# The layer norms of two middle layers move from VectorE to ScalarE, and their group norm is folded into two residual additions

## The edit

All four norm applications of both halves go from DVE to ACT, as x * rstd + (-mean * rstd) in one activation, as layer 0 already does. POOL's root makes the additional vector `shift` = -mean * rstd. The step `yn` is gone: `x2` is one DVE instruction with a scale, x = y * g_a + x, and g_b is added in `x3`, the addition after the feed-forward block. POOL and PE now wait for the applications on ACT. All due times of `c` from T on are new, and so are `D_AT` and the places of d's first loads and splits.

```diff
-    def root(self, pool):
+    def root(self, pool, shifted=False):
         pool.tensor_scalar(self.var[:], self.mv[:, :, 1], EPS, None, ALU.add)
         pool.drain()
-        return pool.tensor_tensor(self.rstd[:], self.var[:], self.power[:], ALU.pow)
+        if shifted:
+            pool.tensor_scalar(self.shift[:], self.mv[:, :, 0], -1.0, None, ALU.mult)
+        i = pool.tensor_tensor(self.rstd[:], self.var[:], self.power[:], ALU.pow)
+        if shifted:
+            pool.drain()
+            i = pool.tensor_tensor(self.shift[:], self.shift[:], self.rstd[:], ALU.mult)
+        return i
...
+    def apply_by_scalar(self, act, out, x, j):
+        return act.activation(out, x, ACT.Identity, bias=self.shift[:, j:j + 1], scale=self.rstd[:, j:j + 1])
...
# the thread normal(t, k, name, *free) of vector(dve) moves to scalar(act) with the same waits
+                    act_s[t].done(norm[t].apply_by_scalar(act, xn[t][:, j % 2], x[t][j], j), (name, j))
-                    act_s[t].done(act.activation(bank(t, j), bank(t, j), ACT.Identity, bias=g_b[t][:, j:j + 1], scale=g_a[t][:, j:j + 1]), ("yn", j))
...
-                    waits(dve, t, ("act", "yn", j), ("pool", "xc", j))
-                    dve_s[t].done(dve.tensor_tensor(x[t][j], bank(t, j), x[t][j], ALU.add), ("x2", j))
+                    waits(dve, t, ("pe", "y2", j), ("pool", "xc", j))
+                    dve_s[t].done(dve.scalar_tensor_tensor(x[t][j], bank(t, j), g_a[t][:, j:j + 1], x[t][j], ALU.mult, ALU.add), ("x2", j))
...
-                    dve_s[t].done(dve.tensor_tensor(x[t][j], bank(t, j), x[t][j], ALU.add), ("x3", j))
+                    dve_s[t].done(dve.scalar_tensor_tensor(x[t][j], bank(t, j), g_b[t][:, j:j + 1], x[t][j], ALU.add, ALU.add), ("x3", j))
```

The due times that matter most, before and after:

```diff
-        ("pe", "t1"): (5, 7.2, 9.4, 11.6, 43.22, 44.04, 45.11, 51.91),
-        ("pe", "t3"): (85.2, 86.02, 87.85, 88.67, 117.92, 119.44, 120.96, 122.48),
-        ("pe", "out"): (161.34, 164.24, 171.04, 173.94, 184.91, 187.53, 189.73, 191.93),
-        ("pe", "down"): (112.14, 123.23, 134.03, 153.54, 145.33, 157.44, 167.14, 179.59),
+        ("pe", "t1"): (5, 7.2, 9.4, 11.6, 40.04, 41.54, 43.04, 47.46),
+        ("pe", "t3"): (82.05, 82.87, 83.69, 88.41, 117.93, 119.45, 120.35, 123.97),
+        ("pe", "out"): (161.45, 164.35, 167.25, 170.15, 187.57, 189.77, 191.97, 194.17),
+        ("pe", "down"): (110.3, 120.97, 134.33, 154.55, 146.63, 158.45, 173.05, 182.7),
-        ("dve", "xn1"): (-3.5, -3.4, 5.15, 7.35, 36.41, 37.64, 44.29, 48.16),
-        ("dve", "xn2"): (50.18, 51.04, 54.19, 57.45, 82.88, 83.74, 88.76, 90.18),
-        ("dve", "xn3"): (84.4, 85.2, 86.02, 87.48, 116.82, 118.1, 119.38, 121.07),
-        ("dve", "xn4"): (180.61, 181.43, 183.41, 184.71, 199.44, 200.26, 204.59, 207.31),
+        ("act", "xn1"): (-0.3, -0.2, 6.3, 8.2, 35.91, 36.71, 40.86, 42.36),
+        ("act", "xn2"): (50.94, 51.74, 54.69, 57.34, 83.47, 85.83, 88.21, 90.19),
+        ("act", "xn3"): (81.25, 82.05, 82.87, 87.61, 117.13, 118.35, 119.55, 120.73),
+        ("act", "xn4"): (180.08, 181.28, 182.46, 183.64, 200.99, 201.79, 204.55, 208.21),
-        ("dve", "st2"): (37.03, 41.06, 43.02, 45.59, 70.21, 73.14, 74.43, 79.09),
-        ("dve", "means"): (-6, 46.88, 81.79, 178.11, 22.72, 80.38, 113.35, 195.8),
+        ("dve", "st2"): (39.91, 43.08, 45.03, 47.18, 66.43, 69.65, 78.9, 79.71),
+        ("dve", "means"): (-6, 47.99, 78.3, 174.02, 32.88, 80.52, 113.77, 198.04),
-    D_AT = C_AT + 217.3
+    D_AT = C_AT + 219.5
-    D_LOADS = (-108.7, -60.6, -27.4)
-    D_SPLITS = [("w", 0, -104.4, -103.5), ("w", 1, -103.5, -100.8), ("w", 2, -102.7, -99.3), ("w", 3, -101.4, -97.8), ("w", 4, -98.4, -96.3), ("ctx", 0, -51.4, -50.1), ("ctx", 1, -50.1, -47.5), ("ctx", 2, -48.5, -44.8), ("ctx", 3, -47.2, -42.2), ("w", 5, -27.4, -26.6)]
+    D_LOADS = (-110.2, -61.8, -30.4)
+    D_SPLITS = [("w", 0, -103.6, -102.8), ("w", 1, -97.6, -96.8), ("w", 2, -95.8, -95.0), ("w", 3, -94.0, -93.2), ("w", 4, -92.2, -91.4),
+                ("ctx", 0, -52.6, -51.4), ("ctx", 1, -50.9, -48.7), ("ctx", 2, -49.3, -46.1), ("ctx", 3, -47.6, -41.7), ("w", 5, -30.4, -29.6)]
```

More of the change, by code:

```diff
@@ L1650, in expert_group_and_permuted_ffn @@
         pe_s = [Steps(sem(f"pe{t}"), ordered("pe", t, "g y t1 low hT ffn p grp y2 t3 pick up down out t4")) for t in (0, 1)]
-        act_s = [Steps(sem(f"act{t}"), ordered("act", t, "cs g t1 gates hT xs yn t3 pick gelu acts yT t4")) for t in (0, 1)]
-        dve_s = [Steps(sem(f"dve{t}"), ordered("dve", t, "y means xn1 t1 z hw hT x1 xn2 p row grp gvar affine x2 xn3 t3 pick acts yT x3 xn4 t4"))
+        act_s = [Steps(sem(f"act{t}"), ordered("act", t, "cs xn1 g t1 gates hT xn2 xs xn3 t3 pick gelu acts yT xn4 t4")) for t in (0, 1)]
+        dve_s = [Steps(sem(f"dve{t}"), ordered("dve", t, "y means t1 z hw hT x1 p row grp gvar affine x2 t3 pick acts yT x3 t4"))
                  for t in (0, 1)]
@@ L1739, in roots @@
                     waits(pool, t, ("dve", "means", k))
-                    pool_s[t].done(norm[t].root(pool), ("root", k))
+                    pool_s[t].done(norm[t].root(pool, shifted=True), ("root", k))
             def biased(t):
@@ L1757, in with_context @@
                     yield at("pool", "xc", t, j)
-                    waits(pool, t, ("dve", "xn2", j))
+                    waits(pool, t, ("act", "xn2", j))
                     pool_s[t].done(pool.tensor_tensor(x[t][j], x[t][j], ctx_in[t][:, j], ALU.add), ("xc", j))
@@ L1791, in turned @@
                     yield at("pe", name, t, j)
-                    waits(pe, t, ("dve", made, j))
+                    waits(pe, t, ("act", made, j))
                     if name == "t1" and j == 0:
@@ L1934, in tokens, with normal @@
                     yield at("act", "xs", t, j)
-                    waits(act, t, ("dve", "xn2", j))
+                    waits(act, t, ("act", "xn2", j))
                     act_s[t].done(act.copy(xs(t, 0, j), xn[t][:, j % 2]), ("xs", j))
-            def normal(t):
+            def normal(t, k, name, *free):
                 for j in J:
-                    yield at("act", "yn", t, j)
-                    waits(act, t, ("dve", "affine", 0), ("pe", "y2", j))
-                    act_s[t].done(act.activation(bank(t, j), bank(t, j), ACT.Identity, bias=g_b[t][:, j:j + 1], scale=g_a[t][:, j:j + 1]), ("yn", j))
+                    yield at("act", name, t, j)
+                    waits(act, t, ("pool", "root", k - 1))
+                    if j >= 2:
+                        waits(act, t, *((who, step, j - 2) for who, step in free))
+                    act_s[t].done(norm[t].apply_by_scalar(act, xn[t][:, j % 2], x[t][j], j), (name, j))
             def picked(t):
@@ L1972, in scalar @@
             yield from in_order(prepare(), *(part for t in (0, 1) for part in (
-                contexts(t), keys(t), turned(t, "t1"), gates(t), tokens(t), normal(t), turned(t, "t3"), picked(t), gelus(t), highs(t), downs(t),
-                turned(t, "t4"))))
+                contexts(t), keys(t), normal(t, 1, "xn1", ("pe", "t1")), turned(t, "t1"), gates(t), normal(t, 2, "xn2", ("act", "xs"), ("pool", "xs")), tokens(t),
+                normal(t, 3, "xn3", ("pe", "t3")), turned(t, "t3"), picked(t), gelus(t), highs(t), downs(t), normal(t, 4, "xn4", ("pe", "t4")), turned(t, "t4"))))
         def vector(dve):
@@ L2012, in statistics @@
                 dve_s[t].done(norm[t].means(dve), ("means", k - 1))
-            def normal(t, k, name, *free):
-                for j in J:
-                    yield at("dve", name, t, j)
-                    waits(dve, t, ("pool", "root", k - 1))
-                    if j >= 2:
-                        waits(dve, t, *((who, step, j - 2) for who, step in free))
-                    dve_s[t].done(norm[t].apply(dve, xn[t][:, j % 2], x[t][j], j), (name, j))
             def lows(t, name):
```

48 lines of the change are left out of this document (24 added, 24 removed), and 81 rows, old and new, of the table TIMES.

## The computation

```
x = x + L0_xattn(ln(x), ctx); x = x + L0_ffn(ln(x))
x = x + L1_xattn(ln(x), ctx); x = x + L1_ffn(ln(x))     # L1_ffn: low-rank experts with gates, plus a base product
x = x + L2_xattn(ln(x), ctx, ctx); x = x + L2_ffn(ln(x))
x = x + L3_xattn(ln(x), ctx); x = x + L3_ffn(ln(x))

L2_xattn(q, k, v):            # channels are the 128 rows of a batch entry
  t, p, g = Wt v, Wp q, Wg k
  att = sum over a group of 16 channels of p*g
  y   = Wz (att * t), block-diagonal over 8 groups
  out = (y - mean_group) * rsqrt(var_group + eps) * gn_w + gn_b + v      # gn_w, gn_b: one value a channel
L2_ffn(x): permute columns, up (16 heads, 32 -> 128), gelu, down (128 -> 32), permute back
```

## Baseline

| | |
|---|---|
| median of three runs | 1891.65 us (1889.21 to 1891.81) |
| profiled execution, own time | 1891.4 us |
| its span, first to last instruction | 1889.4 us |
| stretch of program `c` | about 796 to 1052 us of the span |
| PE busy over the span | 1748.8 us (93%) |
| mean granted TensorE clock | 0.967 of full |

### Its profile

The page is one execution under the profiler, slowest core; times in us unless marked ns, Lnnn a source line. Parts: engine busy times, 40 slices in busy tenths (PEclk is TensorE's granted clock), DMA queues, the critical chain, the costliest instruction groups (busy, mean ns, idle before and its releaser), DMA issues.

```text
span 1889.4 us, 26246 instructions
## 1 busy us (share of the span) xinstructions
PE 1748.8 (93%) x8645; PEld 1433.7 (76%) x8645; DVE 1450.3 (77%) x2540; ACT 1067.5 (57%) x2555; POOL 1083.6 (57%) x960
## 2 busy tenths in 40 slices
PE   6878899999999999988799899999999999989999
PEld 4656678888888888776566688888888888778777
DVE  6975699999999996578746788888788887878730
ACT  5335677787777876551453465555655546446620
POOL 7657376555655647355403476776866768537600
PEclk9888999999999999999879899999999999999999
DMA  3002111211121111130001111111111111012111
GB/s 134 1 24 79 45 45 63 67 46 51 45 73 57 45 50 40 33 94 1 23 22 56 37 37 41 56 35 40 38 47 45 34 40 34 30 40 79 43 55 40
DMA packets 54135, 88.07 MB, mean 47 GB/s; under 512 B 9008, under 2 KB 15792, under 8 KB 53744
## 3 DMA queue, kind: packets, MB, share of 16 engines
q1 hardware_dynamic: 54000, 86.39, 15.0%
HBM read 75.62 MB, written 10.75 MB: 46 GB/s over the span
## 4 chain that ended last, share of the span: by engine, by line
DVE 24%; issue 18%; POOLq 17%; PE 17%; POOL 12%; ACT 6%; DVEq 5%; DMA 1%; SPq 0%; ACTq 0%
POOLq L284 10%; POOLq L282 7%; DVE b_st_u L211 6%; PE e_ps L66 5%; PE c_ps L66 5%; POOL d_roped L1108 3%; DVEq L212 3%; PE b_ps_job L66 2%; POOL d_pt_sign L281 2%; POOL d_wo L1113 2%; ACT b_st_sign L192 2%; PE b_ps_o L66 1%; PE a_ps L66 1%; DVE b_qT L1355 1%; POOL d_wq L1113 1%
## 5 line engine op out<-in xcount | busy, mean ns | idle before, releaser
L66 PE MATMUL d_ps_o<-d_wo,d_oT 128*128 128x512 f32 x768 | 193.3, 401 | 8.9 <-DVE d_oT L1354 8.8
L66 PE MATMUL b_ps_job<-xnT,b_wq 128*128 128x512 f32 x768 | 189.1, 398 | 7.4 <-DVE b_qT L1355 7.2
L66 PE MATMUL d_ps_job<-xnT,d_wq 128*128 128x512 f32 x768 | 193.7, 405 | 1.9 <-DVE d_rot_b L1364 1.6
L66 PE MATMUL b_ps_o<-b_wo,b_oT 128*128 128x512 f32 x768 | 189.0, 396 | 4.6 <-DVE b_oT L1355 4.6
L281 POOL TENSOR_SCALAR b_pt_sign<-b_pt_sign 128x512 f32<-128x512 f32 x112 | 80.8, 721 | 192.4 <-ACT b_pt_sign L273 182.2
L1108 POOL TENSOR_TENSOR d_roped<-d_rot_a,d_rot_b 128x512 f32<-128x512 f32 x80 | 103.5, 1294 | 139.1 <-DVE d_rot_b L1364 139.1
L66 PEld LDWEIGHTS d_ps_o<-d_wo,d_oT 128*128 128x128 f32 x768 | 145.5, 191 | 46.4 <-DVE d_oT L1354 13.0
L66 PEld LDWEIGHTS b_ps_o<-b_wo,b_oT 128*128 128x128 f32 x768 | 146.5, 191 | 36.0 <-DVE b_oT L1355 5.3
L66 PEld LDWEIGHTS b_ps_job<-xnT,b_wq 128*128 128x128 f32 x768 | 141.8, 189 | 39.3 <-issue 11.0
L66 PEld LDWEIGHTS d_ps_job<-xnT,d_wq 128*128 128x128 f32 x768 | 143.6, 192 | 34.5 <-issue 3.7
L211 DVE SCALAR_TENSOR_TENSOR b_st_u<-b_st_sign,b_st_u 128x512 f32<-128x512 bf16 x182 | 161.1, 885 | 9.5 <-issue 0.9
(11 more groups left out here) (359 smaller groups left out, 4366.1 us busy)
## 6 DMA issues: line engine op xcount, KB each, us to landing
b_raw<-in_wq_dram SPq DMA_DIRECT2D x32, 256.0 KB, 2.7
b_raw<-in_wo_dram SPq DMA_DIRECT2D x32, 256.0 KB, 2.7
d_raw<-in_wq_dram SPq DMA_DIRECT2D x32, 256.0 KB, 2.7
d_raw<-in_wo_dram SPq DMA_DIRECT2D x32, 256.0 KB, 2.8
e_nat<-dequantized SPq DMA_DIRECT2D x30, 256.0 KB, 3.0
b_st_v<-in_quantized_dram SPq DMA_DIRECT2D x13, 256.0 KB, 3.2
dequantized<-b_st_u SPq DMA_DIRECT2D x13, 256.0 KB, 3.5
a_ctx_in<-in_ctx_dram SPq DMA_DIRECT2D x8, 256.0 KB, 5.1
```

Of the source, the lines that this page charges most:

```text
L66: i = pe.matmul(out, a, b, start=first and t == 0, stop=last and t == len(terms) - 1)
```

## Expected

PE, busy 93%, was taken to bound the kernel, so gains lie only where it stands or runs at half clock. Steps -2.1 - 2.8 - 1.2 + 1.8 + 4.6 - 4.0 - 2.5 = -6.2 us gave 1885.4, range 1877 to 1893.

## Timing with the edit

Faster: a run takes 0.5% less time than it did.

| | before | changed |
|---|---|---|
| median | 1889.98 us (1884.17 to 1891.81, 5 runs) | 1881.3 us (1876.18 to 1883.64, 5 runs) |
| ratio | | 0.995 (0.9934 to 0.9966) |
| the profiled execution, its span | 1891.4, 1889.4 | 1880.96, 1879.1 |

The changed kernel is 9.4 us faster (1890 x 0.005), between 6.4 and 12.5.

A forecast was written before the change was run, and what follows sets the result against it.

The forecast's parts named there:

- the forecast case: Whole changed stretch: the steps sum to -6.2 us, time 1885.4, own range 1881 to 1888; chance 0.42.
- The end of b: End of layer b: two applications leave DVE ahead of b_oT for a waiting ACT, exponentials start earlier; -2.1 us.
- To the hT product: Up to the second half's hT product: DVE sheds applications of xn1 and xn2, less root and remaining waits; -2.8 us.
- To the first t3 transpose: From hT to the first t3 transpose: DVE is the bound and loses applications and statistics ahead of it; -1.2 us.
- To the first down product: From t3 to the first down product: ACT's eight applications and eight casts follow in a row; +1.8 us.
- The gelu stage: First down product to d's first product: four applications join ACT's densest part, last down wait grows; +4.6 us at old clock.
- its clock: Gelu stage: a third of some 12 us lost at half clock is recovered; -4 us, bounds -12 to +4.
- The seam to d: d's first product to its first scores: two pairs of applications leave DVE's chain for idle ACT; -2.5 us.
- The first (the gelu stage takes the front's gain back): Rival: front gains, gelu stage takes them back with the clock as before; -2.2 us, 1889.4; chance 0.22.
- the second (full clock there): Rival: PE stays at full clock through the gelu stage; -14 us, 1877.4; chance 0.22.
- The third: Rival: latency at each turn, 0.9 us more for each of seven norms on the path; +6.3 us, 1897.7; chance 0.08.
- The fourth rival: One or two new half-clock stretches, at the end of b and the last down product; +4.6 us, 1896.2; chance 0.06.

The follow-up runs named there:

- late_xn1: Kernel before with one edit: the first half's four xn1 applications due later, still on DVE; ratio 0.9996 to the kernel before.
- ops_old_order: The changed kernel's instructions with every due time, d's start and weight steps of the kernel before; ratio 0.9987 to the kernel before.
- again: The changed kernel run once more, unaltered; 1880.47 us, ratio 0.9954 to the kernel before.
- fill: Changed kernel plus 32 extra products on PE, results unread, put into three of its waits; ratio 0.9953 to the kernel before.
- order_old_ops: Changed kernel's new order, but norms applied by DVE from the short root and group norm by ACT; ratio 0.9992 to the kernel before.
- dve_xn3: Changed kernel with the norm before the experts' choice (xn3, both halves) back on DVE with its short root; ratio 0.9951 to the kernel before.
- dve_xn4: Changed kernel with the norm before d (xn4, both halves) back on DVE with its short root; ratio 0.9957 to the kernel before.
- slow_root: Changed kernel with the power in each of c's eight roots on POOL taken twice, some 1.2 us more each; ratio 0.9972 to the kernel before.
- yn_on_act: Changed kernel with the group norm applied by ACT again, ahead of a plain addition; ratio 0.9990 to the kernel before.

## Afterwards

### Why the prediction was right, and where not

The sum was -6.2 us; the changed stretch gave -5.9 and -7.1, and the forecast case is nearest to what came: a gain ahead of t3, about nothing between t3 and d's first product, a gain in the seam. The total gave -9.4 and -8.7 by the ratios, with intervals that reach to -6.4 and -5.7. So the forecast of the gain is at the edge or beyond; the 2 to 3 us more than the stages show have no place in the traces. (The profile of before began the stretch 2 to 6 us later than all but one of the others, but that is one execution, and does not move a median.) That the sum fits so well is in part luck: the step to hT gave 0.6 to 2.2 instead of 2.8 and the one to the first down product cost 0.9 more than forecast, and the gelu stage, 2.3 us better than forecast, made up for them. By its steps:

**The end of b, -2.1.** -2.36 and -2.33. The size was right and the reason wrong. It is the due time, 3.2 us later, that takes the pair from in front of b_oT; `late_xn1` has all of it with the applies on DVE, and `ops_old_order`, with them on ACT at the old time, loses 1.0. I had seen that they would come behind b_probT, and booked it to the engine. PE's idle time fell by 1.7; the rest of the 2.4 goes with the clock, 6.7 us at half clock before and 3.3 after.

**To the hT product, -2.8.** -0.62 and -2.17. DVE's busy share did fall (43.90 of 49.21 us to 39.03 of 48.59), but PE's idle time did not (6.1 and 6.3), and there was no half clock here before and there is 5.8 or 1.9 us now, behind a new wait of 1.87 us for DVE's statistics. The step took DVE's work for what PE waited on, and left the clock out.

**To the first t3 transpose, -1.2.** -1.04 and -0.88. The transpose came at 904.56 with a wait of 5.52 us; I had 906.2 and 6.7. The earlier time is the draw ahead of the stretch: counted from the o product of unit 60, the gain up to t3 is 4.0 us (5.4 in `again`), where I had 6.1. The step is not the DVE work that I priced: PE's idle time falls by 4.2 us and its busy time grows by 3.2, since the new order puts more products into the wait (57 in the stage with the order alone, 52 with the instructions alone). The order alone leaves 6.2 us idle, the instructions alone 10.5; both stages are 22 us long, the first with 9.7 us at half clock, the second with 6.6.

**To the first down product, +1.8.** +2.65 and +2.73, but not from ACT's eight applications in a row. PE's idle time is unchanged and its busy time grew by 2.6: 7 us more at half clock cost up to 3.6. `fill`, which leaves ACT's row as it is, takes 1.8 back, and `order_old_ops`, with the norms on DVE, is the longest of all here, 30.30.

**The gelu stage, +4.6, and its clock, -4.** Together -1.73 and -1.61 instead of +0.6. The half-clock time fell from 26.5 to 20.8 us, worth at most 2.9, where I had 4. At the same clock the stage is +1.2 at most, not +4.6, and PE's idle time in it fell from 8.7 to 8.0. This is the term that was most mis-sized: xn3 of the second half cost nothing that `dve_xn3` could show (I had 3.3), and the wait before the last down product did not grow from 2.10 to 3 or more; the transposes of t = 0 now stand there, and PE waits 0.65 and 1.55 us, the same in sum. ACT is busy 52.68 of 86.50 us, and applications that fit between gelus are not added to the path.

**The seam to d, -2.5.** -2.80, of which 1.9 are the applies by `dve_xn4`. The rest goes with the clock, 0.88 before and 1.00 now; that is argued, no run separates it.

**The rivals.** The first (the gelu stage takes the front's gain back) and the second (full clock there) both erred on the clock: the half-clock time neither stayed nor went, it fell by a fifth. The third's mechanism is real at two turns: by `slow_root`, 1.2 us more at a root delays PE by 1.2 at the end of b and ahead of t3, and by nothing in the seam. The root's own 0.6 us at the end of b cost nothing because the new order sets the pair just late enough: ACT still casts b_probT until then. The Trainium skill's rule ("ScalarE: Activation LUTs", Rules for kernel authors), to keep additions and multiplications on VectorE, holds for one instruction (0.54 against 0.84) and did not decide the kernel. Of the signs of a wrong prediction, none showed: ACT waits on no root with exponentials or gelus behind it, PE does not wait 4 us before the last down product, and the half-clock time of the six stages went from 50 to 48 us. Of the signs of a right one, the roots (1.95 us), the applications (0.81), the wait of unit 61 (1.24) and the seam (25.72) came; t3's time and wait lay outside their ranges, and the gelu stage at the old clock is 89 at most, not 93. The fourth rival's mechanism came in part, but not at its two places: new half-clock stretches behind t3 and ahead of hT, paid for by those that went.

Open stay the 7 us of `yn_on_act`, of which the stages show 2 to 3, the fold by itself, and the part behind d that takes back what `fill` gains.

### What to carry to other kernels

Here moving work to an idle engine paid only together with its place in that engine's order: the same moves at the old due times, and the new order with the old engines, were each worth nothing that could be told from none. Take the parts of such a change back one at a time, too: two of the four norms could go back to VectorE, each by itself, without a loss in the total that could be told from none, and the group norm could not. Before giving a gain to an engine, look at what stood behind the instruction in its queue, since a later due time on the old engine may give the same. Compare stages between fixed starts with their clock beside them: with draws of up to 6 us at either end of the program, neither a difference of 2 us in the total nor a stage's length without its clock tells what a change did.

### What the hardware showed that I had not expected

- Many waits of 1.9 to 5.5 us were followed by PE at half clock, but not all: in the kernel before, PE went on at full clock behind 2.10 us ahead of the last down product (3.01 us for the dozen). In three waits of the changed kernel, 32 products of 128x512 whose results nobody reads brought the half-clock time of the six stages from 45 to 48 us down to 27, without moving the total.
- Nearly the same instruction stream took 810.3 to 816.0 us to reach one product, and in six profiles of fourteen spent some 4 or 7 us at half clock in a stretch of layer e in which PE hardly waits (57.48 of 60 us busy at 0.94).
- With a root 1.2 us longer, the end of b took 3.9 us more in one profile: 1.2 as the delay itself, the rest as a product of 5.49 us instead of 3.02 and one behind it, at half clock. Behind the same wait of 1.24 us, the product of unit 61 took 4.63 us in one profile and 3.02 in another.
